# A two-layer graph network on one core: the second edge product by features, and GpSimd's wait for landed rows at every third block

**Profiler page.** The page is one execution under the profiler, slowest core; times in us unless marked ns, Lnnn a source line. Parts: engine busy times, 40 slices in busy tenths (PEclk is TensorE's granted clock), DMA queues, the critical chain, the costliest instruction groups (busy, mean ns, idle before and its releaser), DMA issues. The chain is left out here.

```text
span 6428.4 us, 76608 instructions
## 1 busy us (share of the span) xinstructions
PE 4347.5 (68%) x24776; PEld 3545.7 (55%) x24776; DVE 2508.7 (39%) x5228; ACT 1804.0 (28%) x2517; POOL 4368.9 (68%) x4165
## 2 busy tenths in 40 slices
PE   5456566666656666655665656565676999999999
PEld 4344444444444444444444444444454888888886
DVE  5322222222222222222222222222257777777751
ACT  1111111111111111111111111111125777777751
POOL 3666666666666666666666666666646878777761
PEclk9655555555555555555555555555556999999995
DMA  3111111111111111111111111111111111111111
GB/s 88 42 35 35 35 35 35 35 35 35 35 35 35 35 35 35 35 35 35 35 35 35 35 35 35 35 36 35 32 33 40 22 22 22 22 22 22 22 24 33
DMA packets 257338, 216.90 MB, mean 34 GB/s; under 512 B 139070, under 2 KB 189563, under 8 KB 256617
## 3 DMA queue, kind: packets, MB, share of 16 engines
q0 software_dynamic: 133248, 136.74, 11.1%
q1 hardware_dynamic: 123881, 77.59, 4.3%
HBM read 199.53 MB, written 14.40 MB: 33 GB/s over the span
## 5 line engine op out<-in xcount | busy, mean ns | idle before, releaser
L740 POOL DMA_INDIRECT gat<-layer_rows,idx x3992 | 4154.0, 1041 | 1649.1 <-issue 1078.7
L753 PE MATMUL ps<-w1e,edge_buffers 128*128 128x256 f32 x1564 | 796.5, 664 | 1531.5 <-DVE edge_buffers L1016 1527.3
L1016 DVE TENSOR_TENSOR edge_buffers<-ps,gat 128x512 f32<-128x512 f32 x391 | 270.5, 692 | 3149.6 <-DMA gat<-layer_rows,idx 2413.6
L753 PEld LDWEIGHTS ps<-w1e,edge_buffers 128*128 128x128 f32 x1564 | 456.9, 322 | 1699.1 <-issue 1624.7
L1571 ACT ACTIVATE node_buffers<-ps 125x800 bf16<-125x800 f32 x1152 | 954.0, 839 | 350.3 <-PE ps L1622 286.2
L777 PEld LDWEIGHTS ps<-one_hots,edge_buffers 128*128 128x128 f32 x3128 | 720.0, 327 | 455.4 <-issue 421.6
L777 PE MATMUL ps<-one_hots,edge_buffers 128*128 128x80 f32 x3128 | 733.1, 415 | 290.0 <-DVE cT L821 290.0
L961 ACT ACTIVATE node_buffers<-edge_buffers 128x2048 f32<-128x2048 f32 x98 | 187.2, 1910 | 2597.1 <-DVE edge_buffers L1016 2597.1
L1601 PE MATMUL ps<-edge_buffers,node_buffers 125*128 125x192 bf16 x7200 | 764.2, 247 | 0.0
L770 PE MATMUL ps<-w2d,edge_buffers 128*128 128x128 f32 x3128 | 726.5, 405 | 0.0
L770 PEld LDWEIGHTS ps<-w2d,edge_buffers 128*128 128x128 f32 x3128 | 621.0, 295 | 152.1 <-issue 152.1
(11 more groups left out here) (186 smaller groups left out, 2712.7 us busy)
## 6 DMA issues: line engine op xcount, KB each, us to landing
gat<-layer_rows,idx POOLq DMA_INDIRECT x3992
edge_buffers<-in_edge_quads SPq DMA_DIRECT2D x391, 128.0 KB, 2.0
node_buffers<-in_x SPq DMA_DIRECT2D x5, 625.0 KB
layer_rows<-node_buffers SPq DMA_DIRECT2D x25, 125.0 KB
residual_rows<-node_buffers SPq DMA_DIRECT2D x5, 625.0 KB
layer_rows<-node_buffers SPq DMA_DIRECT2D x5, 625.0 KB
node_buffers<-residual_rows POOLq DMA_DIRECT2D x25, 125.0 KB, 4.5
out<-node_buffers SPq DMA_DIRECT2D x25, 125.0 KB
```

Of the source, the lines that this page charges most:

```text
L740: pool.indirect_dma_start(out=gat[:, j, c, :], out_offset=None, in_=table[:, :], in_offset=bass.IndirectOffsetOnAxis(ap=idx[:, half, j, c: ...
L753: mm = pe.matmul(o[:, k * 4 * F:(k + 1) * 4 * F], ea[:, j, k, :], w1e[:, :], start=True, stop=True)
L1016: v.tensor_tensor(zb[:, j // UN % 2, s, :, :], zp[j % 2][:, 0:BC * F].rearrange("p (c f) -> p c f", c=BC), gat[:, s, :, :], ALU.add).then_ ...
```

**Timings so far.**

| quantity | before |
|---|---|
| time, median of 3 runs | 6425.89 us (6418.96 to 6428.84) |
| the profiled execution: its own time / its span | 6430.17 us / 6428.4 us |
| GpSimd busy | 4368.9 us (68%) |
| TensorE matmul busy | 4347.5 us (68%) |
| VectorE busy | 2508.7 us (39%) |
| ScalarE busy | 1804.0 us (28%) |
| first layer's gathers, first and last start | 215.7 to 4689.6 us |

**Computes.**

```python
h = relu(layernorm(x))                                # layer 0
m = silu(layernorm(concat([h[src], ea]) @ W1 + b1) * g1 + be1)
m = silu(m @ W2 + b2)                                 # 400000 x 64
agg = segment_sum(m, dst)
x = x + layernorm(silu(concat([agg, h]) @ Wu + bu)) * gn + bn
h = relu(layernorm(x))                                # layer 1
h = h + segment_sum(h[src], dst)
x = x + relu(h @ M1 + c1) @ M2 + c2
```

**Patch.** Five things, all in the first layer:

- the product by W2 has W2 as the stationary operand and 512 columns of `hT` as the moving one, so its result has features on the partitions; b2 is now a per-partition bias of the SiLU;
- the SiLU writes `msgT`, TensorE turns it back by four transposes, and ScalarE copies the result into `msg`;
- each of the two results has one PSUM buffer (`mp[0]`, `mp[1]`), where the products before alternated between both; `msgT` has two;
- TensorE's order in a step is now window sums, edge products, transposes, back transposes, second products, and the lags of the last stages grow by one;
- GpSimd waits for landed rows after every third block instead of every second.

The split of b2 into three bf16 rows and its 24 small loads in the setup go.

```diff
-                sp.wait_ge(s_b2, 3)
-                for k in range(3):
-                    for c in range(BC):
-                        sp.dma_start(b2rep[k:k + 1, c, :], b2part[:, k, :]).then_inc(s_b2r, 16)
...
-        def second_products(pe, j, o=None):
-
-            o = mp[0] if o is None else o
-            pe.matmul(o[:, 0:BC * F], ones_b[:, :], b2rep[:, :, :].rearrange("o c f -> o (c f)"),
-                      start=True, stop=False, skip_group_check=True)
+        def second_products(pe, j):
+
+            return pe.matmul(mp[0][:, 0:PAIRS * 128], w2d[:, :], hT[:, j, :], start=True, stop=True)
+
+        def back_transposes(pe, half):
+
             for k in range(PAIRS):
-                mm = pe.matmul(o[:, k * 128:(k + 1) * 128], hT[:, j, k * 128:(k + 1) * 128], w2d[:, :],
-                               start=False, stop=(k == PAIRS - 1), skip_group_check=True)
+                mm = pe.transpose(mp[1][:, k * 128:(k + 1) * 128], msgT[:, half, k * 128:(k + 1) * 128], ident[:, :])
             return mm
+
+        def messages_by_feature(a, half):
+
+            return a.activation(msgT[:, half, :], mp[0][:, 0:PAIRS * 128], ACT.Silu, bias=b2col[:, :])
+
+        def messages(a, j):
+
+            return a.activation(msg[:, j, :, :], mp[1][:, 0:BC * F].rearrange("p (c f) -> p c f", c=BC), ACT.Copy)
...
-        NORMED, TURN, HID, SECOND, MSG, HOT, WSUM, WADD = 6, 8, 9, 10, 11, 11, 13, 14
+        NORMED, TURN, HID, SECOND, FEAT, BACK, MSG, HOT, WSUM, WADD = 6, 8, 9, 10, 11, 12, 13, 12, 14, 15
...
-                        if s % 2 and n + 1 < BLOCKS:
+                        if n % 3 == 2 and n + 1 < BLOCKS:
 
                             wait(pool, g_gat[s], rows_before(e, j) * (16 * BC) + 16 * BC)
...
                 def step(e, j):
-                    s, n = lagged(e, j, TURN)
...
-                    s, n = lagged(e, j, SECOND)
-                    if there(n):
-
-                        wait(pe, g_h, n + 1)
-                        wait(pe, g_msg, n + 1 - 2)
-                        second_products(pe, s, mp[(j - SECOND) % 2]).then_inc(g_m, 1)
-                    edges(e, j + EARLY)
                     s, n = lagged(e, j, WSUM)
                     if there(n):
...
                         window_sums(pe, s, msg[:, s, :, :], ag[(j - WSUM) % 2]).then_inc(g_sum, 1)
+                    edges(e, j + EARLY)
+                    s, n = lagged(e, j, TURN)
...
+                    s, n = lagged(e, j, BACK)
+                    if there(n):
+
+                        wait(pe, g_mt, n + 1)
+                        wait(pe, g_msg, n)
+                        back_transposes(pe, (j - BACK) % 2).then_inc(g_bt, 1)
+                    s, n = lagged(e, j, SECOND)
+                    if there(n):
+
+                        wait(pe, g_h, n + 1)
+                        wait(pe, g_mt, n)
+                        second_products(pe, s).then_inc(g_m, 1)
...
                     s, n = lagged(e, j, MSG)
                     if there(n):
 
+                        wait(a, g_bt, n + 1)
+                        wait(a, g_sum, n + 1 - UN)
+                        messages(a, s).then_inc(g_msg, 1)
+                    s, n = lagged(e, j, FEAT)
+                    if there(n):
+
                         wait(a, g_m, n + 1)
-                        wait(a, g_sum, n + 1 - UN)
-                        a.activation(msg[:, s, :, :],
-                                     mp[(j - MSG) % 2][:, 0:BC * F].rearrange("p (c f) -> p c f", c=BC),
-                                     ACT.Silu).then_inc(g_msg, 1)
+                        wait(a, g_bt, n + 1 - 2)
+                        messages_by_feature(a, (j - FEAT) % 2).then_inc(g_mt, 1)
```

More of the change, by code:

```diff
@@ L126, in build_gnn @@
         gcol = sb("gcol", [128, 2])
+        b2col = sb("b2col", [128, 1])
         c1col = sb("c1col", [128, HS])
[L128 to L131, removed]
+        rows = sb("rows", [1, 5, F])
         gb = sb("gb", [128, 3, F])
@@ L173, in build_gnn @@
         sq = view([128, UN, BC, F])
+        msgT = view([128, 2, PAIRS * 128])
         again(XB)
@@ L207, in build_gnn @@
         src_raw = view([128, BLOCKS, BC], i32)
-        b2part = view([1, 3, F], bf16)
-        b2left = view([1, 2, F])
         again(2 * BLOCKS * BC * 4)
@@ L320, in build_gnn @@
         s_wt = sem("worst_transposed")
-        s_b2 = sem("b2_split")
-        s_b2l = sem("b2_rest_ready")
-        s_b2r = sem("b2_repeated")
         s_cen = sem("centred")
@@ L334, in build_gnn @@
         s_b1 = sem("b1_repeated")
-        WL = 16 * 22
+        WL = 16 * 23
         KEYS = 7
@@ L361, in _ @@
                     sp.dma_start(gcol[k * F:(k + 1) * F, 1:2], be1.unsqueeze(1)).then_inc(s_w, 16)
-                for k, row in enumerate((b2, bu, gn, bn, c2)):
+                    sp.dma_start(b2col[k * F:(k + 1) * F, :], b2.unsqueeze(1)).then_inc(s_w, 16)
+                for k, row in enumerate((bu, gn, bn, c2), 1):
                     sp.dma_start(rows[:, k, :], row.unsqueeze(0)).then_inc(s_w, 16)
@@ L402, in _ @@
                 sp.wait_ge(s_pz, 16)
-                sp.wait_ge(s_b2r, 16 * 3 * BC)
             @block.gpsimd
@@ L453, in _ @@
                 v.memset(w1e[:, :], 0.0).then_inc(s_const, 1)
-                v.memset(ones_b[:, :], 1.0).then_inc(s_const, 1)
                 v.memset(ones[:, :], 1.0).then_inc(s_const, 1)
@@ L497, in weights @@
                     v.tensor_copy(b1q[:, :, :], per_tile(b1r[:, :], Q)).then_inc(s_b1, 1)
[L498 to L506, removed]
                 def compare(w):
@@ L663, in step @@
                         a.activation(src_all[:, :, :], src_raw[:, :, :], ACT.Copy).then_inc(s_src, 1)
-                a.wait_ge(s_const, 15)
+                a.wait_ge(s_const, 14)
                 for g in range(CHUNKS + 1):
@@ L669, in _ @@
             def _(pe):
-                pe.wait_ge(s_const, 15)
+                pe.wait_ge(s_const, 14)
                 pe.wait_ge(s_dstep, 18)
@@ L865, in build_gnn @@
         g_m = sem("l0_second_products")
+        g_mt = sem("l0_messages_by_feature")
+        g_bt = sem("l0_messages_turned")
         g_msg = sem("l0_messages_ready")
@@ L927, in step @@
                 def step(e, j):
-                    s, n = lagged(e, j, TURN)
-                    if there(n):
-                        wait(pe, g_n, n + 1)
-                        wait(pe, g_h, n + 1 - 2)
-                        transposes(pe, s, tp[(j - TURN) % 2]).then_inc(g_t, 1)
-                    s, n = lagged(e, j, SECOND)
-                    if there(n):
-                        wait(pe, g_h, n + 1)
-                        wait(pe, g_msg, n + 1 - 2)
-                        second_products(pe, s, mp[(j - SECOND) % 2]).then_inc(g_m, 1)
-                    edges(e, j + EARLY)
                     s, n = lagged(e, j, WSUM)
@@ L947, in step @@
                         window_sums(pe, s, msg[:, s, :, :], ag[(j - WSUM) % 2]).then_inc(g_sum, 1)
+                    edges(e, j + EARLY)
+                    s, n = lagged(e, j, TURN)
+                    if there(n):
+                        wait(pe, g_n, n + 1)
+                        wait(pe, g_h, n + 1 - 2)
+                        transposes(pe, s, tp[(j - TURN) % 2]).then_inc(g_t, 1)
+                    s, n = lagged(e, j, BACK)
[8 more added lines that the diff above has]
+                        second_products(pe, s).then_inc(g_m, 1)
                 with pe.If(flagged(pe) == 0):
@@ L1085, in general @@
                 x_n, x_t, x_h, x_m, x_msg = map(gsem, ("normalised", "transposed", "hidden_ready", "second_products", "messages_ready"))
+                x_mt, x_bt = map(gsem, ("messages_by_feature", "messages_turned"))
             x_dst = gsem("dst_loaded")
@@ L1112, in scalar @@
                         a.wait_ge(x_m, n + 1)
-                        a.activation(msg[:, 0, :, :], mp[0][:, 0:BC * F].rearrange("p (c f) -> p c f", c=BC),
-                                     ACT.Silu).then_inc(x_msg, 1)
+                        messages_by_feature(a, 0).then_inc(x_mt, 1)
+                        a.wait_ge(x_bt, n + 1)
+                        messages(a, 0).then_inc(x_msg, 1)
             def tensor(pe):
@@ L1125, in tensor @@
                         second_products(pe, 0).then_inc(x_m, 1)
+                        pe.wait_ge(x_mt, n + 1)
+                        back_transposes(pe, 0).then_inc(x_bt, 1)
                         pe.wait_ge(x_msg, n + 1)
```

**Estimate beforehand.** The prediction took GpSimd's gathers in the first layer as the bound. 65 fewer waits at 2.42 us remove 157 us, so 6425.9 - 157 = 6269 us, in a range of 6235 to 6325 us.

**After the run.** Change in run time: -3.7%.

| quantity | before | after |
|---|---|---|
| time, median of 8 runs each | 6424.68 us (6418.96 to 6428.84) | 6188.72 us (6184.89 to 6196.45) |
| span of the profiled execution | 6428.4 us | 6186.1 us |
| start to first gather | 215.7 us | 201.3 us |
| first to last gather of the first layer | 4473.8 us | 4251.1 us |
| last gather to end | 1738.8 us | 1733.7 us |

The ratio of after to before is 0.9634, 95% interval 0.9623 to 0.9644: faster by 236 us, where 157 us was forecast. The gathers are still the pace; the edge stage holds 223 of the 242 us between the two spans, the setup 14 and the rest 5.

A forecast was written before the change was run, and what follows sets the result against it.

The forecast's parts named there:

- The pace: First layer's edge stage: GpSimd's gathers, eight a block and 3128 in all, set the pace; TensorE and ScalarE lie off the path.
- The number of waits and the idle time of one: GpSimd's waits for landed rows fall from 195 to 130, each with 1.97 us of idle time beyond the usual gap.
- one price, 2.42 us: Each GpSimd wait costs 1.97 us of gap plus 0.45 us in the first gather; 65 fewer save 157 us.
- The setup: Small setup work removed and one more pipeline step at the end: a few microseconds, in opposite directions.
- TensorE's work: First layer: about 8 us a block of an 11.4 us period, growing 0.5 to 1 us, under the new 11.0 us.

**Why the prediction was right in direction and too small.**

The main cause: GpSimd's gathers set the pace of the first layer's edge stage, and every pause for landed rows interrupts them. With only the pause moved from every second to every third block, the kernel before went from 6421.8 to 6204.2 us, and its edge stage from 4473.8 to 4252.1 us; with everything changed the stage is 4251.1 us.

- **The pace: right.** The forecast had GpSimd as the bound and TensorE and ScalarE off the path. TensorE's busy share fell and its clock rose from 0.54 to 0.70 of full speed, and neither shows in the time: with the old products and a clock of 0.56 the stage was as long.
- **The number of waits and the idle time of one: right.** 65 fewer at 1.97 us net, 128 us, was forecast; the traces give 128.2 us. VectorE could use the rows of the last block 1.5 us behind its last gather with three blocks in flight too, and waiting only every fourth block gained another 53 us, so the queue has room beyond this.
- **The step that failed: a wait was given one price, 2.42 us, multiplied by the number of waits, and where the waits fall was put at nothing.** With as many waits as before, but after the even blocks instead of the odd ones, the kernel took 6304.3 us instead of 6420.5. So 116 us hang on the place alone. Of the 2.42 us, 0.45 us is the long gather behind the wait. That is no price of a wait but of what VectorE does beside it: it is paid where VectorE multiplies a block at once after its sum, which it does in three of the four blocks of its round. The waits after every odd block nearly always met it (190 of 195), waits at every third block in 95 of 130. So the first gathers gave 42.5 us instead of 29.
- **Missing from the sum, and the largest term that it lacked: 32 gaps of 1.4 us.** They stood behind the first gather after a wait, at every 96th gather, and held 35 us beyond the usual gap. The row of gaps by releaser hid them among 2933 gaps, as "issue". They are there only where a wait stands after every twelfth block from block 13 on, also with the product changed. They are gone with the waits at every third block, at every fourth, and after even blocks. What makes them was not found.
- **Missing from the sum: the gathers in the middle of a block.** Some of them start inside VectorE's multiplication or its one-hot comparison and take 1.2 to 1.3 us. They held 16.5 us less in the changed kernel. That this comes from the waits is not shown: three kernels with one and the same edge stage held 43.4, 48.8 and 65.3 us there.
- **The setup: right sign, too small.** It was called a few microseconds. 24 loads of 128 bytes held SyncE's queue for 21.6 us, ahead of the source rows that GpSimd needed; about 7 us of this is paid by whichever load comes first at that place. Without them the source rows came 14.1 us sooner and the first gather started 14.4 us sooner. Putting 24 such loads back moved it by 20 us, 16 of them by the loads. But 24 loads from device memory moved the source rows by 7.3 us and the first gather by only 2 us, so what lies between the two is not fully known.
- **TensorE's work: wrong, without effect.** It was said to be 8 us a block and to grow by 0.5 to 1 us; the 605 us of 1000 of its own rows are 6.9 us a block. Over 4140 us of the stage it fell from 2477.6 us for about 362 blocks to 2203.0 us for about 381, from 6.9 to 5.8 us a block. By the groups of the trace the old product and its bias kept TensorE busy for 1.87 + 0.56 us a block, and the new product and its back transposes for 1.20 + 0.85 us; the forecast had put the records of 512 columns alone at 2.0 to 2.6 us. The unchanged products, which ran at the higher clock, fell by another 0.36 us a block (the edge product from 2.04 to 1.88 us). Where the rest of the fall is was not traced.

Of the difference between the two spans, 242 us, the stage holds 128.2 + 42.5 + 16.5 + 35.4, the setup 14.4 and the rest 5. The forecast had the first and two thirds of the second; the 85 us that it lacked are 35 in the gaps, 20 in setup and rest, 17 in the gathers in the middle of a block and 13 in the first gathers.

On the long gathers the Trainium skill, page "SBUF — State Buffer", section "SBUF: two separate sides", states that VectorE and GpSimd share a port pair as an exclusive lock: a VectorE operation in a two-port mode, or one with two inputs in SBUF against a GpSimd instruction that reads SBUF, holds it for its whole length if it starts first, and the other waits. The traces agree: the gather reads its indices from SBUF, and all 2312 long gathers of the eight traces (over 1.1 us) started inside the multiplication or the comparison, which read two tensors in SBUF, and ended 0.81 to 0.83 us after its end. None is long beside the sum alone, one of whose inputs is in PSUM, and none that was running before the operation began took more than 0.97 us.

**What to carry to other kernels.**

Where one engine issues without pause, count its pauses and look at one of them in the timeline, but price separately the idle time and what the engine pays by running beside another just after: the first goes with the number of waits, the second with where they fall in the neighbour's round. Moving the waits by one block, with their number kept, was worth half of the gain from dropping a third of them. Look also at what stands in front of a critical load in a queue: here two dozen tiny loads held up the first gather by 14 us.

**What the runs showed of the hardware.**

- An indirect gather of 128 rows of 256 bytes takes GpSimd 0.94 us, with 0.30 us between two. When it starts more than 0.03 us into VectorE's multiplication or comparison, both with two inputs in SBUF, it ends no earlier than 0.81 us after that operation and takes up to 1.40 us; when it is running already (2656 times in eight traces) it takes at most 0.97 us.
- A wait of GpSimd for its own gathers costs 2.2 to 2.3 us of idle time in every kernel, with 16, 24 or 32 gathers since the last one (443.1/195 = 2.27, 295.1/130 = 2.27, 223.8/97 = 2.31).
- 24 loads of 128 bytes from on-chip memory held SyncE's queue for 21.6 and 22.6 us, 24 of 256 bytes from device memory for 13.9 us. In each case, and in the changed kernel without them, the first load at this place took about 7 us.
- TensorE's granted clock rose from 0.54 to 0.70 of full speed in the stage with the product at 512 columns and TensorE's order changed, with less busy time, and to 0.69 with these changed and the wait left; with the wait alone it was 0.56. It alternates between 1.2 and 2.4 GHz in every trace. Which of the two changes raises it was not tested.
- Two of ten executions with all but the wait changed took 6308.8 and 6311.5 us where the others took 6393 to 6405, and one of four with the wait at every fourth block took 6046.8 where the others took 6135 to 6137. None of the short ones was profiled; it is open what made them 85 to 90 us shorter.
